# One scan over two channel blocks and two states (1024 columns) in the Mamba phase

## The chip, the cores and the metric
The kernel runs on one core of a Trainium2 chip. The metric is the device time of one execution in microseconds; less is better. TensorE is called PE, VectorE DVE, ScalarE ACT, GpSimd POOL and SyncE SP.

## The reference
A small network over x of 4096 tokens and 256 features: linear attention, a feed-forward block, two Mamba layers and a mixture of experts, each behind a layer norm and added to x. The change lies in the Mamba layers alone. For each of 512 channels (e) and 16 states (n) they compute

```python
delta = softplus(einsum('blr,er->ble', delta, dtw) + dtb)
dA = exp(delta[..., None] * -exp(a_log))
mi = delta[..., None] * Bm[:, :, None, :] * xb[..., None]
def scan_fn(carry, inp):
    h, v = carry
    v = BETA * v + mi_t
    h = dA_t * h + v
    y_t = einsum('ben,bn->be', h, C_t)
```

so a velocity v with the fixed decay 0.6, and a state h with a decay that varies by token, channel and state.

## The kernel before
The phases run one after the other; `mamba_phase` runs once per layer. It cuts the 4096 tokens into 16 pieces of CM = 256 columns. On chip, channels lie on the 128 partitions in KI = 4 blocks (m), tokens on the free axis. A piece's 16 states go by pairs: NG = 2 states (a), NPAIR = 8 pairs (p). One slot is one pair and one block, so a piece has HALF = 32 slots; one pass over them, which also carries the head of the next piece, is called a turn here. A group is two slots: one half of the blocks (2g and 2g+1) of one pair, k = 2p+g, 16 groups per piece.

What the engines do in slot `at` of a turn, each in its own program order:
- PE (`slots`, L1308): `velocity` (L1288) computes v of slot `at`+2 by 8 bf16 matmuls (L1298, L1300) into one of the four PSUM banks VB[m]; it waits until the scans of the slot four earlier have read that bank. `accumulate` (L1275) adds the product of an earlier group into Y with two identity matmuls (L1283). Then come the tail of the piece before (output projection, L1272, slots 7 and 8) and the head of the next (input projection L1213 in slots 28 to 3, L1222, L1229, L1240, transposes of u L1248 in slot 20, carry matmuls L1256 and L1259 in slot 23).
- DVE (`slots`, L1021): `scan` (L1009) runs two scans of 256 columns (L1019), one for each state, with the entering state `hlast` as the scalar start value. Then the tail (in slot 3 four gate operations L1000, which wait for the last accumulations of the piece before; in slot 9 the residual add L1006) and the head (convolutions L965 in slots 1 and 3, six operations each; clamp L973 in slot 13; L977, L982 and delta L984 in slots 16 and 17; Ulo L990 in slot 22; clo L994 in slot 25).
- ACT (`decays`, L1140): dA = exp(rate * delta), two operations of 256 columns per slot, four slots ahead; `keep_last` (L1151) copies the last column of h into `hlast` once per pair; and the head's activations.
- POOL: `product` (L887) multiplies the h of a whole group by C into one of two buffers hc (L895), once `accumulate` has read the buffer; and the head's products: matrices L840, L846, u L877 (slot 18), the gating L885 (slot 3).
- SP moves the carry (chi, clo) of the next piece between its partitions; the velocity of the next piece, issued by PE in slot 30, waits for those DMAs.

Semaphores count scans one by one (`scan_done`), velocities by slot (`v_psum`) and decays one by one (`da_done`). An engine's wait stops all that stands behind it in its order.

## Time and profile before
| | us |
|---|---|
| median of 3 runs | 4340.58 |
| lowest, highest | 4337.49, 4362.33 |
| the profiled execution | 4348.82 |
| its span, first to last instruction | 4347.0 |
| PE busy | 3439.8 (79%) |
| DVE busy | 2853.4 (66%) |
| POOL busy | 2088.3 (48%) |
| ACT busy | 1959.2 (45%) |

Busy times are over the whole span, of which the two Mamba layers take the part from about 1000 to 3577 us. Times inside the execution are counted from the span's start. In rows of the trace "L1019" is a line of the kernel, the arrow goes from what an operation reads to what it writes, and a square bracket gives the idle time of the engine before the row and what ended it. Buffer numbers are left out: m_bank is any of the PSUM banks.

### The profile page before, as it was taken

What the parts mean: (1) busy time and instruction counts of PE and PEld (TensorE: products, weight loads), DVE (VectorE), ACT (ScalarE), POOL (GpSimd) and SP (SyncE); (2) the same over time, 40 slices, a digit from 0 to 9 for tenths busy, and PEclk for the clock granted to TensorE, in tenths of its full rate; (3) what the DMA queues carried; (4) which work ended last, traced back from release to release, by engine and by line L of the source; (5) the groups of instructions that cost most, each with busy time, mean ns of one, the idle gap of its engine ahead of it and who ended that gap; (6) DMA issues with size and microseconds to landing.
All of it is one profiled execution on the core that took longest, in us unless ns stands there. A gap on an engine that the chain in (4) does not pass through costs nothing. (4 is left out here: it accounts for less than half of the span.)

```text
span 4347.0 us, 70779 instructions
## 1 busy us (share of the span) xinstructions
PE 3439.8 (79%) x20348; PEld 2281.5 (52%) x20349; DVE 2853.4 (66%) x4863; ACT 1959.2 (45%) x4196; POOL 2088.3 (48%) x1206
## 2 busy tenths in 40 slices
PE   6888878954888888888874888888888873599980
PEld 4454545633555555555542555555555543488870
DVE  3444442335887888888865887888888867655545
ACT  1212111214666666666634666656666643233320
POOL 0101000012767767676762776767676665422216
PEclk8787877976999999999986999999999995699995
DMA  1000000011221323122221222313222115211113
GB/s 51 0 0 0 0 9 13 0 57 32 68 63 49 79 51 76 51 67 62 51 67 33 63 66 52 78 52 75 55 56 74 51 52 176 87 46 48 46 41 109
DMA packets 151529, 228.95 MB, mean 53 GB/s; under 512 B 25106, under 2 KB 83890, under 8 KB 149556
## 3 DMA queue, kind: packets, MB, share of 16 engines
q1 hardware_dynamic: 143156, 202.30, 17.4%
q0 software_dynamic: 8064, 23.08, 1.8%
q8 instruction: 127, 2.08, 0.2%
q14 instruction: 182, 1.49, 0.1%
HBM read 119.99 MB, written 23.59 MB: 33 GB/s over the span
## 5 line engine op out<-in xcount | busy, mean ns | idle before, releaser
L895 POOL TENSOR_TENSOR m_hc<-m_h,m_Cb 128x1024 f32<-128x1024 f32 x512 | 1212.2, 2370 | 635.2 <-DVE m_h L1019 358.1
L1019 DVE TENSOR_TENSOR_SCAN m_h<-m_dA,m_hlast,m_bank 128x256 f32<-128x256 f32 x2048 | 1348.2, 726 | 143.2 <-PE m_bank L1300 92.4
L1283 PE MATMUL m_bank<-m_hc,ident 128*128 128x512 f32 x2048 | 1145.0, 648 | 85.3 <-POOL m_hc L895 84.7
L1148 ACT ACTIVATE m_dA<-m_delta,m_rate 128x256 f32<-128x256 f32 x2048 | 881.5, 500 | 25.7 <-DVE m_h L1019 23.1
L1298 PE MATMUL m_bank<-m_M,m_U 128*128 128x128 bf16 x4096 | 607.0, 226 | 215.0 <-DVE m_h L1019 175.0
L1298 PEld LDWEIGHTS m_bank<-m_M,m_U 128*128 128x128 bf16 x4096 | 409.9, 101 | 453.0 <-DVE m_h L1019 301.6
L1300 PE MATMUL m_bank<-m_M,m_U 112*128 112x128 bf16 x4096 | 608.2, 226 | 0.0
L1300 PEld LDWEIGHTS m_bank<-m_M,m_U 112*128 112x128 bf16 x4096 | 414.8, 101 | 197.8 <-issue 169.8
L1283 PEld LDWEIGHTS m_bank<-m_hc,ident 128*128 128x128 f32 x2048 | 331.6, 200 | 138.2 <-POOL m_hc L895 102.7
L965 DVE SCALAR_TENSOR_TENSOR m_cv<-m_xpre,m_conv,m_cv 128x256 f32<-128x256 f32 x384 | 344.5, 938 | 23.1 <-ACT m_cv L1085 18.6
L1213 PE MATMUL m_bank<-m_pair,m_in 128*128 128x256 f32 x1024 | 266.5, 386 | 8.3 <-ACT m_cv L1085 4.6
L1962 ACT ACTIVATE x_h<-x_bank,x_b 128x256 f32<-128x256 f32 x320 | 134.1, 470 | 284.7 <-PE x_bank L1908 268.5
L1868 POOL DMA_INDIRECT x_x_in<-xn_rows,r_from_row x80 | 90.9, 1136 | 348.4 <-PE x_bank L1892 300.4
L1213 PEld LDWEIGHTS m_bank<-m_pair,m_in 128*128 128x128 f32 x1024 | 194.0, 193 | 119.9 <-issue 93.7
L108 POOL TENSOR_SCALAR var_eps<-a_mv 128x4 f32<-128x4 f32 x16 | 3.7, 229 | 521.5 <-DVE a_mv L120 521.5
L398 PE MATMUL a_bank<-a_qh,a_phi 128*128 128x512 f32 x256 | 146.2, 706 | 47.4 <-DVE a_qh L233 38.8
L1908 PE MATMUL x_bank<-x_xhi,r_wlo 128*128 128x256 bf16 x640 | 175.6, 274 | 5.9 <-issue 5.9
L1908 PE MATMUL x_bank<-x_xlo,r_whi 128*128 128x256 bf16 x640 | 175.5, 274 | 0.0
L1908 PE MATMUL x_bank<-x_xhi,r_whi 128*128 128x256 bf16 x640 | 175.4, 274 | 0.0
L1921 PE MATMUL x_bank<-r_whi,x_hlo 128*128 x640 | 174.5, 273 | 0.0
L1921 PE MATMUL x_bank<-r_wlo,x_hhi 128*128 x640 | 174.5, 273 | 0.0
L1921 PE MATMUL x_bank<-r_whi,x_hhi 128*128 x640 | 174.5, 273 | 0.0
(273 smaller groups left out, 5534.6 us busy)
## 6 DMA issues: line engine op xcount, KB each, us to landing
m_Cb<-m_c_rows SPq DMA_DIRECT2D x256, 256.0 KB, 3.3
m_M<-m_Mhi SPq DMA_DIRECT2D x128, 256.0 KB, 4.4
m_M<-m_Mlo SPq DMA_DIRECT2D x64, 256.0 KB, 3.7
m_U<-m_Uhi SPq DMA_DIRECT2D x128, 128.0 KB, 3.4
y_rows<-x_y SPq DMA_DIRECT2D x40, 256.0 KB, 2.1
m_U<-m_Ulo SPq DMA_DIRECT2D x64, 128.0 KB, 3.6
g_stage<-in_e_w SPq DMA_DIRECT2D x8, 1024.0 KB, 5.4
o_stage<-in_e_w SPq DMA_DIRECT2D x16, 512.0 KB, 4.0
```

What stands on the lines that cost most here:

```text
L398: nc.tensor.matmul(B[5 + g % 2][:].rearrange("p (h t) -> p h t", h=4), phi[:, KD + g // 2, t], qh[:, 4 * g:4 * g + 4, t], start=True, stop ...
L895: nc.gpsimd.tensor_tensor(hc[:, g].rearrange("p m a t -> p m (a t)"), h[:, p % 2, 2 * g:2 * g + 2].rearrange("p m a t -> p m (a t)"), Cb[: ...
L965: i = nc.vector.scalar_tensor_tensor(cv[:, m, :], xpre[:, m, k:k + CM], conv[:, m, k:k + 1], cv[:, m, :], ALU.mult, ALU.add)
L1019: nc.vector.tensor_tensor_scan(h[:, p % 2, m, a, :], dA[:, p % 2, m, a, :], VB[m][:, a * CM:(a + 1) * CM], hlast[:, NG * p + a, m:m + 1], ...
L1148: nc.scalar.activation(dA[:, p % 2, m, a, :], delta[:, par, m, :], ACT.Exp, scale=rate[:, m, NG * p + a:NG * p + a + 1]).then_inc(s["da_do ...
L1213: last = nc.tensor.matmul((H0, H1)[g % 2][:, m % 2 * CM:(m % 2 + 1) * CM], w_in[:, k, m * P:(m + 1) * P], xT[:, k, :], start=(k == 0), sto ...
L1283: last = nc.tensor.matmul(Y[g][:], net.ident[:], hc[:, g, :, a, :], start=(p == 0 and a == 0), stop=(p == NPAIR - 1 and a == NG - 1))
L1298: nc.tensor.matmul(to, U1[:, par, j, m * P:(m + 1) * P], M1[:, par, j, NG * p:NG * p + NG, :], start=True, stop=False)
L1300: last = nc.tensor.matmul(to, U2[:, par, j, m * P:(m + 1) * P], M2[:, par, j, NG * p:NG * p + NG, :], start=False, stop=True)
L1908: last = nc.tensor.matmul(out, w_part[:, bass.ts(e * WB + kk * KH + m, P)], x_part[:, par, kk, :], start=(kk == 0 and n == 0), stop=(kk == ...
L1921: last = nc.tensor.matmul(YB[par][:, t * D:(t + 1) * D], h_part[:, par, m, t * P:(t + 1) * P], w_part[:, bass.ts(e * (WB // 2) + KD * KH / ...
L1962: last = nc.scalar.activation(h[:, g % 2, m % 2, :], HB[g][:, m % 2 * SLOT:(m % 2 + 1) * SLOT], ACT.Relu, bias=b1[:, bass.ts(e[par] * KH + ...
```

## The change
One scan now covers a group: two channel blocks by two states by 256 columns, 1024 columns of h, of dA and of two PSUM banks, with start value 0. There are 16 scans per turn in place of 64. At the head of each of its four pieces of 256 the decay dA is zero (column 0 is cleared once, and ACT writes columns 1 to 255 only), so that nothing flows over from the piece before; the state that enters, decayed once, is added to the velocity's column 0 instead. For this ACT and POOL compute `first` = exp(rate * delta of column 0) once per piece, POOL `entry` = first * hlast in two halves (slots 5 and 22), and DVE adds four elements per group to the PSUM (`enter`), in the odd slot, ahead of the scan that reads them. The four VB banks become one tensor; PE issues both velocities of a group in the even slot and signals once; the waits count groups.

```diff
-        hlast = sb("hlast", [P, NS, KI])
+        hlast, first, entry = (sb(t, [P, NPAIR, KI, NG]) for t in ("hlast", "first", "entry"))
...
+                nc.gpsimd.memset(dA[:, :, :, :, 0:1], 0.0)
...
                     if at == 28:
                         pool.wait_ge(s["delta_done"], 1 + q + 1)
+                        nc.gpsimd.tensor_tensor(first[:], rate[:].rearrange("p m (r a) -> p r m a", a=NG),
+                                                delta[:, par, :, 0:1].unsqueeze(1).broadcast_to([P, NPAIR, KI, NG]),
+                                                ALU.mult).then_inc(s["first_in"], 1)
                         nc.gpsimd.tensor_tensor(u[:], delta[:, par], xb[:, par], ALU.mult).then_inc(s["u_done"], 1)
...
+                def entries(q, half):
+                    if half == 0:
+                        pool.wait_ge(s["first_done"], 1 + q + 1)
+                    pool.wait_ge(s["hlast_done"], 1 + AHEAD + (q - 1) * NPAIR + (half + 1) * NPAIR // 2)
+                    rows = slice(half * NPAIR // 2, (half + 1) * NPAIR // 2)
+                    nc.gpsimd.tensor_tensor(entry[:, rows], first[:, rows], hlast[:, rows], ALU.mult
+                                            ).then_inc(s["entry_done"], 1)
...
-                def scan(c, at):
...
-                    for a in range(NG):
-                        dve.wait_ge(s["da_done"], 1 + k * NG + a + 1)
-                        nc.vector.tensor_tensor_scan(
-                            h[:, p % 2, m, a, :], dA[:, p % 2, m, a, :], VB[m][:, a * CM:(a + 1) * CM],
-                            hlast[:, NG * p + a, m:m + 1], ALU.mult, ALU.add).then_inc(s["scan_done"], 1)
+                def enter(c, k):
+                    p, g = k // 2, k % 2
+                    heads = VB[:, 2 * g * 512:2 * (g + 1) * 512].rearrange("p (m a t) -> p m a t", m=2, a=NG)[:, :, :, 0]
+                    dve.wait_ge(s["entry_done"], 1 + c * 2 + k // (NS // 2) + 1)
+                    dve.wait_ge(s["v_psum"], 1 + c * NS + k + 1)
+                    nc.vector.tensor_tensor(heads, heads, entry[:, p, 2 * g:2 * g + 2, :], ALU.add
+                                            ).then_inc(s["fix_done"], 1)
+
+                def scan(c, k):
+                    p, g = k // 2, k % 2
+                    flat = lambda t: t[:, p % 2, 2 * g:2 * g + 2].rearrange("p m a t -> p (m a t)")
...
+                    dve.wait_ge(s["fix_done"], 1 + c * NS + k + 1)
+                    nc.vector.tensor_tensor_scan(flat(h), flat(dA), VB[:, 2 * g * 512:2 * (g + 1) * 512],
+                                                 0.0, ALU.mult, ALU.add).then_inc(s["scan_done"], 1)
...
                     for at in range(HALF):
-                        scan(c, at)
+                        k = at // 2
+                        if at % 2 == 0:
+                            scan(c, k)
+                        elif k + 1 < NS:
+                            enter(c, k + 1)
+                        elif more:
+                            enter(c + 1, 0)
                         tail(c, 1 - par, at)
...
+                    if at == 30:
+                        act.wait_ge(s["first_in"], 1 + q + 1)
+                        nc.scalar.activation(first[:], first[:], ACT.Exp).then_inc(s["first_done"], 1)
...
-                    pe.wait_ge(s["scan_done"], 1 + AHEAD + (c * HALF + at - KI + 1) * NG)
+                    if m % 2 == 0:
+                        pe.wait_ge(s["scan_done"], 1 + AHEAD + c * NS + at // 2 - 1)
...
-                        if at + 2 < HALF:
-                            velocity(c, par, at + 2)
-                        elif more:
-                            velocity(c + 1, 1 - par, at + 2 - HALF)
+                        if at % 2 == 0:
+                            for half in range(2):
+                                if at + 2 < HALF:
+                                    velocity(c, par, at + 2 + half)
+                                elif more:
+                                    velocity(c + 1, 1 - par, half)
```

The order on DVE between the two convolutions, slots 2 and 3 of a turn, before (m0_ marks the first Mamba layer, and the scan is listed as a SCALAR_TENSOR_TENSOR): bank2 and bank3 hold the velocities of the group, and the last row is the first gate operation.

```order
L1016 REGISTER_ALU [waits m0_hc_done]
L1018 ISA [waits m0_v_psum]
L1019 SCALAR_TENSOR_TENSOR m0_h<-m0_dA,m0_hlast,m0_bank2 128x256 [waits m0_da_done]
L1018 REGISTER_ALU
L1019 SCALAR_TENSOR_TENSOR m0_h<-m0_dA,m0_hlast,m0_bank2 128x256 [waits m0_da_done]
L1016 REGISTER_ALU
L1018 ISA [waits m0_v_psum]
L1019 SCALAR_TENSOR_TENSOR m0_h<-m0_dA,m0_hlast,m0_bank3 128x256 [waits m0_da_done]
L1018 REGISTER_ALU
L1019 SCALAR_TENSOR_TENSOR m0_h<-m0_dA,m0_hlast,m0_bank3 128x256 [waits m0_da_done]
L998 REGISTER_ALU
L1000 SCALAR_TENSOR_TENSOR m0_u<-m0_xb,m0_skip,m0_bank4 128x256 [waits m0_acc_done]
```

The same place now; vel is the tensor of the four VB banks, and the first row is the last but one operation of the convolution in slot 1.

```order
L987 SCALAR_TENSOR_TENSOR m0_cv<-m0_xpre,m0_conv,m0_cv 128x256 [waits m0_own_dve]
L987 SCALAR_TENSOR_TENSOR m0_cv<-m0_xpre,m0_conv,m0_cv 128x256
L1042 REGISTER_ALU
L1045 ISA [waits m0_hc_done]
L1047 SCALAR_TENSOR_TENSOR m0_h<-m0_dA,m0_vel 128x1024 [waits m0_fix_done,m0_da_done]
L1035 REGISTER_ALU [waits m0_entry_done]
L1036 TENSOR_TENSOR m0_vel<-m0_vel,m0_entry 128x4 [waits m0_v_psum]
L1020 REGISTER_ALU
L1022 SCALAR_TENSOR_TENSOR m0_u<-m0_xb,m0_skip,m0_bank0 128x256 [waits m0_acc_done]
```

Four scans and two waits for velocities have become one scan; the wait for a velocity now stands in front of the four-element add of the next group, which stands ahead of the gate.

The order on PE in slots 5 and 6 before: the velocity into bank3, two accumulations, then the velocity into bank0 alone and an accumulation.

```order
L1294 ISA
L1298 MATMUL m0_bank3<-m0_M1,m0_U1 128x2x64 [waits m0_scan_done]
...
L1282 ISA [waits m0_hc_done]
L1283 MATMUL m0_bank4<-m0_hc,ident 128x512 [waits m0_gate_done]
L1283 MATMUL m0_bank4<-m0_hc,ident 128x512
L1294 ISA
L1298 MATMUL m0_bank0<-m0_M1,m0_U1 128x2x64 [waits m0_scan_done]
L1300 MATMUL m0_bank0<-m0_M2,m0_U2 128x2x64
...
L1280 REGISTER_ALU
L1282 REGISTER_ALU [waits m0_hc_done]
L1283 MATMUL m0_bank5<-m0_hc,ident 128x512 [waits m0_gate_done]
```

The same place now: sixteen matmuls of one pair (its first two shown) behind one wait for a scan.

```order
L1318 ISA [waits m0_hc_done]
L1319 MATMUL m0_bank0<-m0_hc,ident 128x512 [waits m0_gate_done]
L1319 MATMUL m0_bank0<-m0_hc,ident 128x512
L1331 REGISTER_ALU
L1335 MATMUL m0_vel<-m0_M1,m0_U1 128x2x64 [waits m0_scan_done]
L1337 MATMUL m0_vel<-m0_M2,m0_U2 128x2x64
...
L1318 REGISTER_ALU [waits m0_hc_done]
L1319 MATMUL m0_bank1<-m0_hc,ident 128x512 [waits m0_gate_done]
L1319 MATMUL m0_bank1<-m0_hc,ident 128x512
```

Slot 5 has no velocity of its own any more; slot 6 issues both halves before its accumulation, and slot 7's accumulation follows without one between.

## Rows read from the trace of the kernel before

**Rows 1.** Two turns: us, then busy (count) of PE, PEld, DVE, ACT, POOL; clock.
```profile
1514.91:1589.48 74.57, 66.50 (x409) 40.98 (x408) 62.74 (x91) 48.93 (x107) 54.09 (x28) 0.95 0.26 63
1589.48:1664.31 74.83, 66.73 (x409) 40.98 (x407) 62.65 (x91) 48.99 (x107) 54.14 (x28) 0.95 0.26 64
```

**Rows 2.** TensorE in order of time: start, us, engine, line; idle before.
```profile
1585.16 0.23 PE L1298 MATMUL m_bank<-m_M,m_U 128*128 128x128 bf16 x1 [0.37 <-DMA m_U<-m_clo]
...
1589.65 0.22 PE L1298 MATMUL m_bank<-m_M,m_U 128*128 128x128 bf16 x1
...
1590.11 1.08 PE L1283 MATMUL m_bank<-m_hc,ident 128*128 128x512 f32 x2
...
1594.60 1.93 PE L1283 MATMUL m_bank<-m_hc,ident 128*128 128x512 f32 x4
...
1606.26 0.23 PE L1298 MATMUL m_bank<-m_M,m_U 128*128 128x128 bf16 x1 [4.78 <-DVE m_h L1019]
...
1606.92 2.02 PE L1283 MATMUL m_bank<-m_hc,ident 128*128 128x512 f32 x2
...
1635.79 1.12 PE L1283 MATMUL m_bank<-m_hc,ident 128*128 128x512 f32 x2 [2.41 <-POOL m_hc L895]
...
1639.48 0.29 PE L1298 MATMUL m_bank<-m_M,m_U 128*128 128x128 bf16 x1 [0.27 <-DVE m_h L1019]
...
1641.87 1.07 PE L1248 MATMUL m_bank<-ident,m_u 128*128 128x128 f32 x8 [0.32 <-POOL m_u L877]
...
1719.51 1.06 PE L1248 MATMUL m_bank<-ident,m_u 128*128 128x128 f32 x8 [0.84 <-POOL m_u L877]
```

**Rows 3.** Waits of TensorE, whole execution: us in total, times, longest.
```profile
PE m_bank L1298 <- DVE m_h L1019: 175.0, 58, 5.4
...
PE m_bank L1298 <- DMA m_U<-m_clo: 29.4, 23, 3.3
```

**Rows 4.** VectorE in order of time, slots 0 to 4, 18 and 25.
```profile
1586.28 1.38 DVE L1019 TENSOR_TENSOR_SCAN m_h<-m_dA,m_hlast,m_bank 128x256 f32<-128x256 f32 x2 [1.75 <-PE m_bank L1300]
...
1589.48 4.51 DVE L965 SCALAR_TENSOR_TENSOR m_cv<-m_xpre,m_conv,m_cv 128x256 f32<-128x256 f32 x6
1593.91 2.66 DVE L1019 TENSOR_TENSOR_SCAN m_h<-m_dA,m_hlast,m_bank 128x256 f32<-128x256 f32 x4
1596.57 1.66 DVE L1000 SCALAR_TENSOR_TENSOR m_u<-m_xb,m_skip,m_bank 128x256 f32<-128x256 f32 x4
1598.14 6.77 DVE L965 SCALAR_TENSOR_TENSOR m_cv<-m_xpre,m_conv,m_cv 128x256 f32<-128x256 f32 x6
1604.82 2.65 DVE L1019 TENSOR_TENSOR_SCAN m_h<-m_dA,m_hlast,m_bank 128x256 f32<-128x256 f32 x4
...
1638.05 6.48 DVE L1019 TENSOR_TENSOR_SCAN m_h<-m_dA,m_hlast,m_bank 128x256 f32<-128x256 f32 x10
...
1649.62 0.68 DVE L994 TENSOR_TENSOR m_clo<-m_bank,m_chi 64x512 bf16<-64x512 f32 x1
```

**Rows 5.** The two convolutions (L965): ns min/median/max of six operations each.
```profile
L965 DVE SCALAR_TENSOR_TENSOR m_cv<-m_xpre,m_conv,m_cv x6: 473/482/2277, 1589.5 to 1593.5; 128x256 f32<-128x256 f32 x6
...
L965 DVE SCALAR_TENSOR_TENSOR m_cv<-m_xpre,m_conv,m_cv x6: 473/483/2576, 1598.1 to 1604.4; 128x256 f32<-128x256 f32 x6
```

**Rows 6.** GpSimd in order of time, beside the convolutions.
```profile
1589.13 2.35 POOL L895 TENSOR_TENSOR m_hc<-m_h,m_Cb 128x1024 f32<-128x1024 f32 x1 [2.64 <-PE m_bank L1283]
1593.72 2.49 POOL L895 TENSOR_TENSOR m_hc<-m_h,m_Cb 128x1024 f32<-128x1024 f32 x1 [2.24 <-PE m_bank L1283]
1598.40 2.43 POOL L885 TENSOR_TENSOR m_u<-m_u,m_zs 128x1024 f32<-128x1024 f32 x1 [2.20 <-DVE m_u L1000]
```

**Rows 7.** The scan's group: busy, mean ns, idle before it and what ended it.
```profile
L1019 DVE TENSOR_TENSOR_SCAN m_h<-m_dA,m_hlast,m_bank 128x256 f32<-128x256 f32 x2048 | 1348.2, 726 | 143.2 <-PE m_bank L1300 92.4 <-ACT m_dA L1148 45.7 <-POOL m_hc L895 2.2
```

**Rows 8.** Two small VectorE operations with an operand in PSUM.
```profile
L255 DVE TENSOR_SCALAR a_den<-a_bank 128x16 f32<-128x16 f32 x32 | 5.6, 175 | 101.2 <-PE a_bank L416 101.2
...
L1589 DVE TENSOR_TENSOR r_gate<-g_bank,g_bg 128x32 f32<-128x32 f32 x8 | 1.5, 190 | 10.7 <-PE g_bank L1647 10.7
```

More of the change, by code:

```diff
@@ L68, in sb, with banks, bank_run @@
         return ctx.enter_context(self.nc.sbuf_tensor(name, shape, dt))
-    def banks(self, ctx, name):
-        return [ctx.enter_context(self.nc.psum_tensor(f"{name}{i}", [P, 512], F32)) for i in range(8)]
+    def banks(self, ctx, name, n=8):
+        return [ctx.enter_context(self.nc.psum_tensor(f"{name}{i}", [P, 512], F32)) for i in range(n)]
+    def bank_run(self, ctx, name, n):
+        return ctx.enter_context(self.nc.psum_tensor(name, [P, n * 512], F32))
     def own(self, name):
@@ L658 @@
 HALF = 2 * NS
+ENTRY = 22
 NPAIR = NS // NG
@@ L701, in mamba_phase @@
         c_rows = nc.dram_tensor(nm("c_rows"), (2, NS, CM), F32, kind="Internal").ap()
-        banks = net.banks(ctx, nm("bank"))
-        VB, Y, H0, H1 = banks[0:4], banks[4:6], banks[6], banks[7]
+        VB = net.bank_run(ctx, nm("vel"), KI)
+        banks = net.banks(ctx, nm("bank"), 4)
+        Y, H0, H1 = banks[0:2], banks[2], banks[3]
         halves = lambda bank: bank[:].rearrange("p (k t) -> p k t", k=2)
@@ L786, in carry_next @@
                     if c is not None:
-                        sp.wait_ge(s["v_psum"], 1 + (c + 1) * HALF)
+                        sp.wait_ge(s["v_psum"], 1 + (c + 1) * NS)
                     move(par, 0, HIGH + LOW, s["moved_next"])
@@ L885, in tail, with product @@
                         nc.gpsimd.tensor_tensor(u[:], u[:], zs[:, par], ALU.mult).then_inc(s["gated_done"], 1)
-                def product(c, k, next_scan=1):
+                def product(c, k):
                     p, g = k // 2, k % 2
                     at = c * NS + k
-                    pool.wait_ge(s["scan_done"], 1 + AHEAD + (at + 1) * KI + next_scan)
+                    pool.wait_ge(s["scan_done"], 1 + AHEAD + at + 1)
                     pool.wait_ge(s["acc_done"], 1 + AHEAD + at - 1)
@@ L902, in slots @@
                         if k >= 1:
-                            product(c, k - 1, 0)
+                            product(c, k - 1)
                         elif not first:
-                            product(c - 1, NS - 1, 0)
+                            product(c - 1, NS - 1)
                         for at in (2 * k, 2 * k + 1):
                             tail(c, 1 - par, at)
+                            if at == 5:
+                                entries(c, 1)
+                            if more and at == ENTRY:
+                                entries(c + 1, 0)
                             if more:
@@ L916, in _ @@
                     head(1, 1, at)
+                entries(0, 0)
                 pool.wait_ge(s["y_psum"], 1 + 1)
@@ L924, in _ @@
                 slots(NCM - 1, 1, False, False)
-                product(NCM - 1, NS - 1, 0)
+                product(NCM - 1, NS - 1)
                 tail(NCM, 1, 3)
@@ L1038, in _ @@
                     head(1, 1, at)
+                enter(0, 0)
                 with dve.Fori(0, NCM // 2 - 1) as c2:
@@ L1141, in decays @@
                     p, m = at // KI, at % KI
-                    k = c * HALF + at
                     if at == 0:
                         act.wait_ge(s["delta_done"], 1 + c + 1)
+                    if m % 2 == 0:
+                        act.wait_ge(s["scan_done"], 1 + AHEAD + c * NS + at // 2 - 3)
                     for a in range(NG):
-                        act.wait_ge(s["scan_done"], 1 + AHEAD + (k - 2 * KI) * NG + a + 1)
                         act.sem_inc(net.carrier, 1)
-                        nc.scalar.activation(dA[:, p % 2, m, a, :], delta[:, par, m, :], ACT.Exp,
+                        nc.scalar.activation(dA[:, p % 2, m, a, 1:CM], delta[:, par, m, 1:CM], ACT.Exp,
                                              scale=rate[:, m, NG * p + a:NG * p + a + 1]).then_inc(s["da_done"], 1)
                 def keep_last(c, p):
-                    act.wait_ge(s["scan_done"], 1 + AHEAD + (c * NPAIR + p + 1) * KI * NG)
+                    act.wait_ge(s["scan_done"], 1 + AHEAD + (c * NPAIR + p + 1) * 2)
                     act.sem_inc(net.carrier, 1)
-                    nc.scalar.copy(hlast[:, NG * p:NG * p + NG, :], h[:, p % 2, :, :, CM - 1].rearrange("p m a -> p a m")
-                                   ).then_inc(s["hlast_done"], 1)
+                    nc.scalar.copy(hlast[:, p], h[:, p % 2, :, :, CM - 1]).then_inc(s["hlast_done"], 1)
                 def slots(c, par, more, more2, first=False):
@@ L1301, in velocity @@
                                                 M2[:, par, j, NG * p:NG * p + NG, :], start=False, stop=True)
-                    last.then_inc(s["v_psum"], 1)
+                    if m % 2:
+                        last.then_inc(s["v_psum"], 1)
                 def late(c, k, a):
```

14 lines of the change are left out of this document (6 added, 8 removed).

## The prediction

> **What bounds the kernel now.** I read the table by stretches first, then the order of time on TensorE (PE), VectorE (DVE) and GpSimd (POOL) over one turn of the loop (the 32 slots of one piece of 256 columns), then the waits. A turn with its head work takes 74.6 to 74.8 us; in it PE is busy 66.5 to 66.7, DVE 62.7, POOL 54.1 [rows 1]. There are 30 such turns (15 per layer: the last piece of a layer has no next one to prepare), and one is followed here, with PE's slot 0 at 1589.65 [rows 2]. PE runs nearly without a break except at four places: 4.78 us for a scan at 1606.26 (slot 6), 2.4 us for GpSimd's product in slot 18, a few tenths in slot 20 (0.27 for a scan, then 0.32 or in the next turn 0.84 for GpSimd's u), and 0.37 us or more for the carry's DMA in slot 30 [rows 2]. All waits of a velocity for a scan come to 175.0 us in 58, those for the carry to 29.4 us in 23 [rows 3]. So PE's order of work sets the time, and what DVE does counts where PE stands for it.
>
> The large stall is a DVE chain with no gap: convolution (4.51), four scans (2.66), the four gate operations (1.66), convolution (6.77), two scans; PE resumes at 1606.26, 1.44 us after the last two began at 1604.82 [rows 2, 4]. The convolutions are slow for a reason that matters here: five of the first's six operations take 0.48 us and one 2.28, it began at 1589.48 and ended with GpSimd's product (1589.13 to 1591.48). In the second two of six are held, up to 2.58 us, while GpSimd works from 1598.40 on [rows 4 to 6]. The scans, with one operand in PSUM, are not held: mean 726 ns over 2048 [rows 7].
>
> **The wide scan.** Today a scan of 256 columns costs 2.65/4, 0.65 us of DVE's time end to end [rows 4]. No row shows one of 1024. Small DVE operations take 175 and 190 ns [rows 8], so at most about 0.16 of the 0.726 is paid once and 0.566 per 256 columns: 0.16 + 4 x 0.566 = 2.42 us long, 2.35 in a row. That is the value I take. The ends: 4 x 0.726 = 2.9 us (nothing is paid once), and 1.4 us if further columns stream as the gate operation's do (0.40 us apart at 256 columns [rows 4], less 0.16, three times, on 0.65). The four-element add in PSUM is 0.17 us, between nothing beside a wait and the 0.19 of the larger row. DVE per turn: 64 x 0.65 = 41.6 becomes 16 x (2.35 + 0.17) = 40.3, so only 1.3 us less; POOL gains three small operations (0.2 to 0.4 each), ACT one of about 0.2. These are estimates from the small rows.
> The Trainium skill, page "DVE: opcode table, instruction layouts, handler registers and perf-mode slots", section 6 (datapath and trigger behaviour), says that the built-in scan feeds back over a stage and runs at half throughput. No run here shows the wide one; at two cycles per column it would be 2.25 us in a row as an estimate from that page, and the sum below would fall by some 8 us. It speaks against the hope that a wide scan streams like an add.
>
> **Slots 0 to 6: 1.5 us later.** The velocities of a group of four scans are now issued as one pair, in the even slot, and DVE's add for group k+1 stands behind scan k and ahead of the head work of the odd slot. Three effects:
> - The first convolution must now wait for PE's slot 0 instead of slot 31. Slot 0 begins at 1589.65. A velocity's data were used 1.12 us after its start (1585.16 to 1586.28), the second half of the pair takes 0.46 more (1589.65 to 1590.11) [rows 2, 4], so the add starts by 1591.23 and the convolution by 1591.4. Before it started at 1589.48, but its first operation was held until GpSimd ended at 1591.48. So this delay of 1.9 us is hidden: it costs nothing while that product holds the convolution anyway.
> - The scan behind it ends at 1593.91 + 2.35 = 1596.26, the add by 1596.45. The gate operations then need the last two accumulations of the piece before, which PE ends at 1594.60 + 1.93 = 1596.53 [rows 2]; ahead of these now stand six velocity halves instead of five, 0.47 more: 1597.0. Before, the gate began at 1596.57. So +0.47, and the scan's saving here is lost.
> - PE's slot 6 waited for the first half of a group (two scans, 1.44 us from start to PE's start). Now it waits for the whole: 2.42 + 0.05. So +1.03.
> Together S, the end of the large stall, moves by 1.5 us. The stall itself grows from 4.8 to about 6 us. After it PE runs at the lower of its clocks for some 3 us (2.02 us for a pair of accumulations, against 1.08) [rows 2]; I take that as unchanged.
>
> **S to slot 18: nothing.** All PE work from slot 6 to slot 9 is the same in sum, and from there GpSimd's own row of work to the product that slot 18 waits for is in the same order. The wide scans deliver each group before GpSimd asks for it; ACT's decays and SP's move of the next carry now count whole groups, which are done well before either needs them, and GpSimd's two entry products wait for last columns kept several slots earlier. Pairing saves nothing per matmul.
>
> **Slot 20: 0.45 us.** The velocity pair there now waits for a whole scan after delta (+1.03) and is 0.47 longer. The transposes behind it (L1248) had slack of 0.32 in this turn and 0.84 in the next, which was a wait for u [rows 2]; u itself is 0.25 later, since the small product `first` stands ahead of it on GpSimd. So they start 1.2 or 0.7 later; slot 21 gives 0.47 back. Left: 0.7 or 0.2, mean 0.45.
>
> **Slot 30: 0.45 us.** Ulo stood behind ten scans from 1638.05, 6.4 us; now behind three wide ones and three adds, 7.4 us. clo in slot 25 (1649.62 [rows 4]) has an add ahead of it that needs PE's slot 24 and its whole pair, which I put at 0.5 us after chi is ready (the pair's extra 0.46). So the carry leaves about 0.9 later while PE is 0.45 later. The DMA wait of slot 30, present in 23 turns, grows by the rest.
>
> **Sum.** 1.5 + 0.45 + 0.45 = 2.4 us per turn, x 30 = 72 us. The profiled execution took 4348.82 us, its span 4347.0 and 1.8 around it: 4421 after. It was 8.2 us above the median 4340.58, so the prediction for the median is 4340.6 + 72 = 4413. With 2.9 us scans the terms are about 2.0, 0.9 and 0.9: 3.8 x 30 = 114, 4455. With 1.4 us scans they are 0.5 (0.47 + 1.4 - 1.39), 0 and 0: 4356.
>
> **Rivals.**
> (a) *The same time.* The wide scan costs nearly 1.4 us. Then PE's larger waits take the freed DVE time and only the accumulations' 0.47 stays: about 4356. For it: nothing in the trace gives the slope. Against: 726 ns for 256 columns is far above the 476 to 480 ns of other DVE operations of that size.
> (b) *Faster.* The mechanism would be the same fast scan plus a gate that does not wait: if PE reaches the last accumulations early enough, the chain to slot 6 is shorter by 1.3 + 0 (2.66 against 1.4, the last scan equal), Ulo no longer waits (-0.4 at slot 30) and the shorter stall leaves PE less of the low clock, say 0.6 of what it lost. 2.3 x 30 = 69, 4272. It decides from a gate start before 1595.5 in this turn's times; the row of 1594.60 speaks against it, since accumulations there end at 1596.53.
> (c) *Much slower.* The cover of the first convolution is lost. Its six operations then run from 1591.4 at 0.45 us spacing; the last starts at 1593.7, and GpSimd's next product began at 1593.72 [rows 6]. If that one is caught it is held 2.4 us; 0.55 of this hides behind the accumulations, 1.85 stays: (2.4 + 1.85) x 30 = 128, 4468. It needs an add only 0.1 us later than I work out; but the two later turns differ in phase, so it would hardly hit all.
> (d) That the change doesn't do what it says has no price: the order shows 16 wide scans and adds per turn.
>
> **Chances.** Forecast 0.46, (a) 0.28, (b) 0.12, (c) 0.14. The range 4300 to 4465 leaves out (b) and about half of (c); the forecast's own range is 4385 to 4455. A measurement here can tell about 1% from no change. Faster by over 1% (below 4297): 0.12. Within 1%: 0.28. Slower by over 1% (above 4384): 0.60.
>
> **What would show it.** The groups of the scan: 512 at about 2.42 us, with 512 adds at 0.17. The wait of the velocity for the add or scan in slot 6 at 6 us, in 30 turns. The convolution's start about 1.2 us after PE's slot 0, with its end 4.3 us after that slot's start as now. The gate waiting for PE in every turn. DMA waits of slot 30 above 29.4 us in sum. Wrong if scans measure under 2 us, if turns are not longer than 75, if the convolution's last operation is the held one, or if PE's stalls in slots 18 to 30 grow more than that of slot 6.

## The result, and the profile after
The changed kernel took 4397.98 us (median of 4 runs, 4389.73 to 4402.26) beside 4342.68 for the kernel before in the same comparison: 1.0117 times as long, 95% interval 1.0082 to 1.0152. That is 55 us slower; 72 were forecast. The profiled execution's span is 4394.7 us, 47.7 above the 4347.0 before.

The page, its engine line and the groups of the new scan and of the four-element add (count, busy us, mean ns, idle before):

```profile
PE 3449.1 (78%) x20348; PEld 2330.6 (53%) x20349; DVE 2724.0 (62%) x3839; ACT 1961.0 (45%) x4228; POOL 2117.5 (48%) x1304
...
L1047 DVE TENSOR_TENSOR_SCAN m_h<-m_dA,m_vel 128x1024 f32<-128x1024 f32 x512 | 1168.9, 2283 | 50.5 <-DVE m_vel L1036 8.7
...
L1036 DVE TENSOR_TENSOR m_vel<-m_vel,m_entry 128x4 f32<-128x4 f32 x512 | 81.9, 160 | 430.2 <-PE m_vel L1337 428.7
```

VectorE is busy 129 us less than before, and the time still went up: it was not the bound. The wide scan takes 2283 ns where four took 4 x 726 [rows 7].

Two turns of layer 0 (us, busy and count of PE, PEld, DVE, ACT, POOL; clock), to be read beside [rows 1]:

```profile
1540.00:1616.96 76.96, 65.69 (x404) 41.86 (x403) 58.14 (x58) 48.47 (x108) 54.61 (x30) 0.92 0.24 61
1616.96:1693.90 76.94, 66.48 (x415) 42.80 (x416) 59.25 (x60) 49.77 (x111) 55.65 (x31) 0.92 0.24 61
```

PE's work is what it was; the turn is longer by idle time. VectorE in one of these turns, slots 1 to 4, the places of [rows 4]:

```profile
1600.17 0.17 DVE L1036 TENSOR_TENSOR m_vel<-m_vel,m_entry 128x4 f32<-128x4 f32 x1 [1.66 <-PE m_vel L1337]
1600.27 3.11 DVE L987 SCALAR_TENSOR_TENSOR m_cv<-m_xpre,m_conv,m_cv 128x256 f32<-128x256 f32 x6
1603.30 2.28 DVE L1047 TENSOR_TENSOR_SCAN m_h<-m_dA,m_vel 128x1024 f32<-128x1024 f32 x1
1605.49 0.15 DVE L1036 TENSOR_TENSOR m_vel<-m_vel,m_entry 128x4 f32<-128x4 f32 x1
1606.37 1.65 DVE L1022 SCALAR_TENSOR_TENSOR m_u<-m_xb,m_skip,m_bank 128x256 f32<-128x256 f32 x4 [0.72 <-PE m_bank L1319]
1607.94 6.76 DVE L987 SCALAR_TENSOR_TENSOR m_cv<-m_xpre,m_conv,m_cv 128x256 f32<-128x256 f32 x6
1614.62 2.28 DVE L1047 TENSOR_TENSOR_SCAN m_h<-m_dA,m_vel 128x1024 f32<-128x1024 f32 x1
```

And TensorE: slot 0's first velocity, the last accumulations of the piece before, the stalls of slots 6, 18 and 20, and slot 30.

```profile
1599.04 0.22 PE L1335 MATMUL m_vel<-m_M,m_U 128*128 128x128 bf16 x1
...
1604.40 1.93 PE L1319 MATMUL m_bank<-m_hc,ident 128*128 128x512 f32 x4
...
1616.96 0.29 PE L1335 MATMUL m_vel<-m_M,m_U 128*128 128x128 bf16 x1 [6.20 <-DVE m_h L1047]
...
1646.21 2.78 PE L1319 MATMUL m_bank<-m_hc,ident 128*128 128x512 f32 x4 [2.43 <-POOL m_hc L912]
...
1650.82 0.29 PE L1335 MATMUL m_vel<-m_M,m_U 128*128 128x128 bf16 x1 [1.83 <-DVE m_h L1047]
...
1670.77 0.22 PE L1335 MATMUL m_vel<-m_M,m_U 128*128 128x128 bf16 x1
```

The stall of slot 6 is 6.20 us (4.78 before [rows 2]), slot 20 now waits 1.83 for a scan (0.27), and slot 30 waits for no DMA. TensorE's waits over the execution, the counterpart of [rows 3]:

```profile
PE m_vel L1335 <- DVE m_h L1047: 267.5, 66, 6.2
...
PE m_bank L1319 <- POOL m_hc L912: 77.1, 36, 2.4
...
PE m_vel L1335 <- issue: 13.3, 6, 3.0
...
PE m_vel L1335 <- DMA m_U<-m_clo: 6.0, 8, 1.9
```

Waits for scans rose by 92.5 us (175.0 before), those for the carry fell by 23.4 (29.4 before). "issue" is idle time of TensorE that no semaphore explains: 13.3 us in 6 waits, up to 3.0 us long. The kernel before has such breaks too, more of them but shorter:

```profile
PE m_bank L1298 <- issue: 10.1, 8, 1.7
```

The table gives, for each kernel, the time from the first to the last residual add of a layer, and the mean of 12 turns in the middle of it (the same marker). It was read the same way in every profile.

| kernel | layer 0, us | layer 1, us | mean turn, layers 0 and 1 |
|---|---|---|---|
| before | 1178.0 | 1181.1 | 76.25, 76.50 |
| after | 1187.1 | 1219.0 | 76.92, 79.47 |

Of the 47.7 us, 9.1 came in layer 0 and 37.9 in layer 1, though both run the same instructions. In layer 1, five turns stand out with 82.6, 82.4, 81.9, 80.9 and 83.8 us; the others take 76.2 to 78.4. Six passes of a loop over two turns have five jumps back, and each of the five long turns holds one. There (the idle is before the second row):

```profile
2688.33 0.22 PE L1337 MATMUL m_vel<-m_M,m_U 112*128 112x128 bf16 x1
2691.54 0.23 PE L1335 MATMUL m_vel<-m_M,m_U 128*128 128x128 bf16 x1 [2.99 <-issue]
...
2692.45 2.02 PE L1319 MATMUL m_bank<-m_hc,ident 128*128 128x512 f32 x2
2694.26 1.48 PE L1249 MATMUL m_bank<-m_pair,m_in 128*128 128x256 f32 x4
```

TensorE breaks off after six matmuls of slot 0's velocity pair, for 3.0 us. The accumulations behind it take 2.02 instead of 1.07 and the projection 1.48 instead of 1.03: the granted clock of 2691.6 to 2694.3 was 0.53, so near the lower level of 1.2 GHz. Four of the five breaks (2.3 to 3.0 us) were followed by such a stretch (0.50 to 0.67), the fourth, of 2.29 us, by none. The stretches behind the first and the fourth (columns as in the table of turns above; the clock is 0.53 and 1.00):

```profile
2691.60:2694.30 2.70, 2.70 (x13) 1.67 (x14) 1.57 (x5) 2.00 (x6) 0.00 (x0) 0.53 0.12 39
...
3170.80:3173.50 2.70, 2.70 (x17) 1.91 (x18) 1.90 (x6) 2.66 (x7) 0.00 (x0) 1.00 0.27 84
```

### The profile page after: what moved, and what is told of

Read it like the earlier page. It is cut to its first block and busy times, and to the rows that moved or that the text cites. A ratio compares the mean times of both kernels' runs of the same rounds, so it can differ in the third digit from the quotient of the medians.

```text
span 4394.7 us, 66587 instructions
## 1 busy us (share of the span) xinstructions
PE 3449.1 (78%) x20348; PEld 2330.6 (53%) x20349; DVE 2724.0 (62%) x3839; ACT 1961.0 (45%) x4228; POOL 2117.5 (48%) x1304
## 5 line engine op out<-in xcount | busy, mean ns | idle before, releaser
L1047 DVE TENSOR_TENSOR_SCAN m_h<-m_dA,m_vel 128x1024 f32<-128x1024 f32 x512 | 1168.9, 2283 | 50.5 <-DVE m_vel L1036 8.7
L1319 PE MATMUL m_bank<-m_hc,ident 128*128 128x512 f32 x2048 | 1103.7, 650 | 77.4 <-POOL m_hc L912 77.1
L1185 ACT ACTIVATE m_dA<-m_delta,m_rate 128x255 f32<-128x255 f32 x2048 | 881.9, 499 | 27.8 <-DVE m_h L1047 19.3
L1335 PE MATMUL m_vel<-m_M,m_U 128*128 128x128 bf16 x4096 | 563.3, 227 | 287.4 <-DVE m_h L1047 267.5
L1335 PEld LDWEIGHTS m_vel<-m_M,m_U 128*128 128x128 bf16 x4096 | 412.2, 102 | 445.2 <-DVE m_h L1047 338.1
L1337 PE MATMUL m_vel<-m_M,m_U 112*128 112x128 bf16 x4096 | 564.1, 227 | 0.0
L1319 PEld LDWEIGHTS m_bank<-m_hc,ident 128*128 128x128 f32 x2048 | 370.0, 204 | 272.3 <-issue 178.3
L1337 PEld LDWEIGHTS m_vel<-m_M,m_U 112*128 112x128 bf16 x4096 | 417.3, 102 | 79.9 <-issue 68.3
L1036 DVE TENSOR_TENSOR m_vel<-m_vel,m_entry 128x4 f32<-128x4 f32 x512 | 81.9, 160 | 430.2 <-PE m_vel L1337 428.7
L987 DVE SCALAR_TENSOR_TENSOR m_cv<-m_xpre,m_conv,m_cv 128x256 f32<-128x256 f32 x384 | 303.4, 831 | 22.6 <-ACT m_cv L1119 18.1
L1948 PE MATMUL x_bank<-x_xhi,r_whi 128*128 128x256 bf16 x640 | 175.0, 273 | 0.0
L1948 PE MATMUL x_bank<-x_xlo,r_whi 128*128 128x256 bf16 x640 | 175.0, 273 | 0.0
```

The source lines that it names most:

```text
L987: i = nc.vector.scalar_tensor_tensor(cv[:, m, :], xpre[:, m, k:k + CM], conv[:, m, k:k + 1], cv[:, m, :], ALU.mult, ALU.add)
L1047: nc.vector.tensor_tensor_scan(flat(h), flat(dA), VB[:, 2 * g * 512:2 * (g + 1) * 512], 0.0, ALU.mult, ALU.add).then_inc(s["scan_done"], 1)
L1185: nc.scalar.activation(dA[:, p % 2, m, a, 1:CM], delta[:, par, m, 1:CM], ACT.Exp, scale=rate[:, m, NG * p + a:NG * p + a + 1]).then_inc(s[ ...
L1319: last = nc.tensor.matmul(Y[g][:], net.ident[:], hc[:, g, :, a, :], start=(p == 0 and a == 0), stop=(p == NPAIR - 1 and a == NG - 1))
L1335: nc.tensor.matmul(to, U1[:, par, j, m * P:(m + 1) * P], M1[:, par, j, NG * p:NG * p + NG, :], start=True, stop=False)
L1337: last = nc.tensor.matmul(to, U2[:, par, j, m * P:(m + 1) * P], M2[:, par, j, NG * p:NG * p + NG, :], start=False, stop=True)
```

## The experiments
Times of the kernel before in the three comparisons: 4349.55 (first four kernels), 4345.31 (next four), 4345.29 (last four). Ratios are to it, with 95% intervals.

**1. The add of group 1 behind the first convolution** (changed kernel).

```diff
                         if at % 2 == 0:
                             scan(c, k)
+                        elif at == 1:
+                            pass
                         elif k + 1 < NS:
...
                             head(c + 2, par, at + OFF - HALF)
+                        if at == 1:
+                            enter(c, 1)
```

> The changed kernel with one thing moved: the four-element add for group 1 stands behind the first convolution (slot 1) instead of ahead of it, so that the convolution no longer waits for the velocity that PE issues in slot 0. Theory A (the placement of the add exposes DVE to PE's slot 0; in the first Mamba layer this is hidden, in the second PE's break of 2.3 to 3.0 us at the loop's edge falls into that slot and goes straight into the large stall): the first layer stays at 76.9 us a turn, the second falls from 79.2 to about 77.2, so about 28 us less in all, near 4370. Theory B (the size of the scan alone sets the loss; the second layer's extra time comes from something else): no change, 4398, with the long turns of the second layer still above 82 us.

Measured 4397.68 us, 1.0115 (1.0087 to 1.0142). Layer 0 is unchanged (mean turn 76.92, layer 1187.1 us), so the delayed start of the first convolution costs nothing there, as the prediction had it: GpSimd's product covers it, and the gate waits for TensorE's accumulations in any case. Layer 1 was expected to fall by 28 us and fell by 8 (1219.0 to 1210.9, mean turn 78.78): its breaks are still there (2.3 to 2.8 us), and of what they cost only these 8 us hang on the add's place. The medians don't show them.

**2. Only the pairs and the coarse wait** (kernel before, narrow scans, no add).

```diff
-                    pe.wait_ge(s["scan_done"], 1 + AHEAD + (c * HALF + at - KI + 1) * NG)
+                    if m % 2 == 0:
+                        pe.wait_ge(s["scan_done"], 1 + AHEAD + (c * HALF + at - KI + 2) * NG)
...
-                        if at + 2 < HALF:
-                            velocity(c, par, at + 2)
-                        elif more:
-                            velocity(c + 1, 1 - par, at + 2 - HALF)
+                        if at % 2 == 0:
+                            for half in range(2):
+                                if at + 2 < HALF:
+                                    velocity(c, par, at + 2 + half)
+                                elif more:
+                                    velocity(c + 1, 1 - par, half)
```

> The kernel before with only PE's part of the change: both velocities of a group issued in the even slot behind one wait for all four scans of the group two earlier. The scans stay 256 columns wide and there is no add. Theory A (the loss in slot 6 comes from the coarser wait of PE): the large stall ends after four scans instead of two, 1.3 us later, and the gate waits 0.47 longer, so turns of about 76.25 + 1.3 to 1.8 and 40 to 50 us more than before, near 4385. Theory B (the loss comes from the wide scan or its add on DVE): no change against the kernel before, 4343.

Measured 4400.87 us, 1.0131 (1.0098 to 1.0164); turns of 78.46 in both layers.

```profile
PE m_bank L1299 <- DVE m_h L1019: 303.8, 96, 6.6
```

The waits for scans are larger than with the wide scan (267.5), and a turn is 2.2 us (layer 0) longer than before. The loss is TensorE's new order and wait, the two together; the wide scan with its add gives 1.5 us of it back (78.46 against 76.92). This kernel has no "issue" break ahead of a velocity. That its time comes out so near the changed kernel's is a coincidence: it loses more in every turn and nothing at the breaks.

**3 and 4. The second convolution later on VectorE.** From slot 3 to 4 in the changed kernel:

```diff
-                    if at in (11, 13):
+                    if at in (11, 14):
```

> The changed kernel with the second convolution moved from slot 3 to slot 4 on DVE, behind the wide scan of group 2. Theory A (PE's stall of 6.2 us is the DVE chain gate, convolution, scan, and PE has no other work then): PE goes on with slot 6 at once, and the convolution lies beside it; what follows is a shorter wait of slot 7 for the convolution's product (L1258). About 4 us less per turn, 30 turns, so about 4280; the stall of the velocity for a scan in slot 6 falls under 1 us. Theory B (DVE is simply short of time in these slots and the stall only moves to slot 8): less than 1 us per turn, above 4368.

and to slot 5 in the kernel before:

```diff
-                    if at in (11, 13):
-                        g = (at - 11) // 2
+                    if at in (11, 15):
+                        g = (at - 11) // 4
```

> The kernel before with the second convolution moved from slot 3 to slot 5 on DVE, behind the four scans of group 2. Under theory A of the run with the convolution in slot 4 the same gain comes without the wide scan: the stall of 4.8 us goes, part of it comes back in slot 7; about 3 us per turn and 4250. If the wide scan is worth anything once the chain is broken, the changed kernel with its convolution moved is the faster of the two; if both stay 50 us apart, the granularity of PE's waits costs the same in any order.

Measured 4235.04 us, 0.9735 (0.9708 to 0.9762), and 4208.43 us, 0.9671 (0.9643 to 0.9699), both some 40 us better than expected. So the chain of [rows 4] (convolution, scans, gate, convolution, scan) was what made the large stall. With the second convolution behind the scan that slot 6 waits for, turns fall to 71.9 us, and in layer 0 the two kernels are equal (71.87 and 71.84). The 27 us between them are again layer 1: 73.91 against 71.62. The second is the fastest kernel of this study, and beats both.

**5 and 6. Moving the code.** Three, and five, repeats of layer 1's first velocity, ahead of its first turn: the same values into the same bank, so that all code behind lies further on in TensorE's instruction memory. The edit for three (for five, 6 in place of 4):

```diff
-                velocity(0, 0, 0)
+                for _ in range(4 if layer else 1):
+                    velocity(0, 0, 0)
                 velocity(0, 0, 1)
```

> The changed kernel, with three repeats of the first velocity (24 matmuls, the same values into the same bank) on TensorE ahead of layer 1's first turn. They cost about 1.5 us once and shift everything behind them in TensorE's instruction memory. Theory A: the 2.3 to 3.0 us breaks in the middle of slot 0's velocity pair at the head of layer 1's loop come from where that code lies; they vanish or change size, layer 1's mean turn falls from 79.5 towards layer 0's 76.9, and the time from 4398 to about 4365. Theory B: the breaks come from the work around them (a semaphore, DVE's add): same turns, 4399 to 4400.

> As the kernel with three repeats, but with five (40 matmuls). Theory A: the breaks differ from those with three repeats, since the code lies elsewhere again; between 4363 and 4402, and the time goes with the sum of the breaks. Theory B: the same as with three, 4399 to 4401.

Measured 4368.31 us, 1.0052 (1.0035 to 1.0069), and 4370.91 us, 1.0051 (1.0032 to 1.0069), so 30 and 27 us less than the changed kernel by 24 or 40 matmuls *more*. Layer 1 now takes 1188.1 and 1187.6 us, like layer 0 (1187.2 in both), and the breaks are gone. I had expected three and five repeats to give different breaks; both give none. The profile has a witness: a DMA queue of the kind "instruction". In layer 1 (2450 to 3400 us) of the changed kernel (packets, MB, share):

```profile
q8 instruction: 52, 0.85, 0.4%
```

and of the kernel with three repeats:

```profile
q8 instruction: 9, 0.15, 0.1%
```

Over the execution it is 100 packets against 55, of 16.4 KB each: 45 more, nine for each of the five jumps back. The queue is not named after an engine; since its extra packets come at TensorE's jumps, I take it for TensorE's. So TensorE loads its loop anew at each of these jumps, and keeps it once the code lies elsewhere. Layer 0 of the changed kernel keeps it (15 packets in 1150 to 2250 us, none in 1355 to 2130). Loading goes with the repeats here and not with the length of a turn: experiments 1, 3 and 8, without repeats, have 100 packets like the changed kernel at layer 1 turns of 78.8, 73.9 and 83.0 us, and experiments 7, 9, 10 and 11, with them, all have 55 at turns of 71.7 to 76.9. The kernel of experiment 2 has 55 as well.

The place is not all of it. The kernel before has 127 packets, 72 above 55, or nine for each of eight of its ten jumps. In layer 0 its first two jumps load nothing (no packet in 1355 to 1655 us), and the next three load nine each; this is the stretch of the third, 1655 to 1810 us:

```profile
q8 instruction: 9, 0.15, 0.5%
```

The kernel of experiment 4 has the same TensorE program in the same place, and loads at the first, third and fifth jump of layer 0 and at two of layer 1. What decides between them is open. The price differs as well: at those eight jumps the kernel before takes 5.6 to 6.4 us from slot 30 to the next slot 0, where other turns take 4.5, which comes to 11 us in all. The Trainium skill, page "Advanced Engine Details and Errata", section ISA Cache, gives TensorE 128 KB in lines of 16 KB (256 instructions). The packets' size agrees. Eight such lines, an estimate from that page, against the nine packets seen per jump could explain why a shift matters; no run here shows the capacity.

**7. Both: the convolution in slot 4, and three repeats.** The two edits above together.

> The changed kernel with the second convolution in slot 4 of a turn, and three repeats of layer 1's first velocity. Theory A: layer 1's turns fall from 73.9 to layer 0's 71.9, which is the whole distance of 26.6 us to the kernel before with its convolution moved: about 4208. If the breaks with three repeats stay or grow, the changed kernel with three repeats shows the same. Theory B: 4235 to 4237.

Measured 4218.27 us, 0.9689 (0.9664 to 0.9715); turns 71.88 and 71.66, layer 1 1113.5 us (1141.1 without the repeats). The two Mamba layers together take 2230.3 us, exactly as in the kernel of experiment 4, yet the median is 10 us above that one's and above what was expected. What differs lies in the phases ahead (the first residual add came at 1094.2 against 1083.1 us); over all profiles it came between 1079 and 1099 us, with the code there unchanged. So a difference of some 10 us between medians of this study can come from outside the change, and the time of the two layers is the sharper measure: layer 0 took 1187.1 or 1187.2 us in the changed kernel and in experiments 1, 5 and 6.

**8. Wide scans, but one velocity per slot on TensorE.**

```diff
-                        if at % 2 == 0:
-                            for half in range(2):
-                                if at + 2 < HALF:
-                                    velocity(c, par, at + 2 + half)
-                                elif more:
-                                    velocity(c + 1, 1 - par, half)
+                        if at + 2 < HALF:
+                            velocity(c, par, at + 2)
+                        elif more:
+                            velocity(c + 1, 1 - par, at + 2 - HALF)
```

> The changed kernel (wide scans, add), but TensorE issues each velocity in its own slot again, one half per slot; only the even one waits for a scan. Theory A (the doubled velocity ahead of TensorE's other work is a price of its own, 0.47 us at the gate and at slot 20): layer 0's turns fall from 76.9 to about 76.2, unless the add in slot 1 now waits for TensorE's slot 1, which puts the first convolution about 1 us later and shows it caught by GpSimd's next product: then about 78. Theory B (only the wait for a whole group costs): turns at 76.9 and the stall of slot 6 at 6.2 us. I hold the later convolution for the likelier: about 4425.

Measured 4501.13 us, 1.0343 (1.0318 to 1.0369); turns of 80.34 and 83.03, more than I expected. VectorE and, below, GpSimd at that place:

```profile
1632.68 0.17 DVE L1036 TENSOR_TENSOR m_vel<-m_vel,m_entry 128x4 f32<-128x4 f32 x1 [1.71 <-PE m_vel L1337]
1632.79 4.82 DVE L987 SCALAR_TENSOR_TENSOR m_cv<-m_xpre,m_conv,m_cv 128x256 f32<-128x256 f32 x6
```

```profile
1633.85 2.56 POOL L912 TENSOR_TENSOR m_hc<-m_h,m_Cb 128x1024 f32<-128x1024 f32 x1 [2.25 <-PE m_bank L1319]
```

The add waits for slot 1's velocity, the convolution begins 3.0 us behind PE's slot 0 velocity (here at 1629.78) and not 1.2, and GpSimd's next product catches it: one operation lasts 2585 ns, the other five about 484. The stall of slot 6 becomes 7.60 us. This is rival (c) of the prediction, and the pair in the even slot keeps the changed kernel clear of it, though barely. There GpSimd's next product was

```profile
1603.05 2.55 POOL L912 TENSOR_TENSOR m_hc<-m_h,m_Cb 128x1024 f32<-128x1024 f32 x1 [2.19 <-PE m_bank L1319]
```

while the convolution of 1600.27 ended at 1603.38: its last operation, of about 0.48 us, had begun 0.15 us ahead of that product. The Trainium skill, page "SBUF — State Buffer", section "SBUF: two separate sides", says that a VectorE operation with two inputs in SBUF and a GpSimd one that reads SBUF take one port pair by turns, each for a whole instruction; the row agrees, and so do the scans, which have an input in PSUM: all 512 of the changed kernel took 2266 to 2289 ns.

**9. The second convolution in slot 5, three repeats** (edits as in 4 and 5, on the changed kernel).

> The changed kernel with three repeats of layer 1's first velocity and the second convolution in slot 5. In slot 4 it left a wait of 4.1 us at most and 52 us in sum for a scan, turns of 71.9 and 71.7, and 4218. Theory A: those waits are hidden or paid elsewhere (GpSimd sets the turn then): 71.6 to 71.9 again, 4205 to 4220, no better than the kernel before with its convolution there (4208). Theory B: the wait still costs; with it gone a turn takes about 70.5: 4175 to 4185.

Measured 4217.12 us, 0.9695 (0.9674 to 0.9716); turns 71.88 and 71.97: as in slot 4. TensorE's waits:

```profile
PE m_bank L1319 <- POOL m_hc L912: 121.4, 67, 2.4
...
PE m_vel L1335 <- DVE m_h L1047: 72.6, 36, 4.1
PE m_bank L1258 <- ACT m_xb L1129: 54.1, 32, 2.8
```

The waits for a scan even grew (52.3 us in slot 4), and the turn did not follow them. Waits for GpSimd's products are 121.4 us, as with the convolution in slot 4 (120.6), against 77.1 in the changed kernel; in the kernel of experiment 4 they are 131.5, while its waits for scans are only 28.5. Two kernels with so different waits for VectorE and the same turn fit theory A, GpSimd's row of products setting it; that was not tried by a faster GpSimd.

**10. clo one slot later** (changed kernel, three repeats).

```diff
-                    if at == 35:
+                    if at == 36:
```

> The changed kernel with three repeats of layer 1's first velocity, and clo one slot later, behind a wide scan (2.3 us). The kernel with the repeats alone took 4368, with 3.6 us of DMA waits at the carry. Theory A: clo's own DMAs stand behind six of chi, which stand behind others in SyncE's queue, so clo has 4.7 us of slack: the same time, 4366 to 4371. Theory B (the prediction's step for slot 30: the carry leaves when clo is done): 2.3 us more of DMA wait in each of 30 turns, 4430 to 4437.

Measured 4365.80 us, 1.0052 (1.0033 to 1.0070): nothing. VectorE finishes clo, and SyncE's queue issues the carry:

```profile
1658.28 0.66 DVE L1016 TENSOR_TENSOR m_clo<-m_bank,m_chi 64x512 bf16<-64x512 f32 x1
```

```profile
1656.92 0.50 SPq L743 DMA_DIRECT2D m_Cb<-m_c_rows  x1
1657.47 3.73 SPq L778 DMA_DIRECT2D m_U<-m_chi  x6
1661.24 1.85 SPq L778 DMA_DIRECT2D m_U<-m_clo  x3
```

Even 2.3 us later, clo is done at 1658.94, 2.3 us before its DMAs leave. They stand behind six of chi, and those behind other transfers.

**11. The last accumulations ahead of the pair in slot 2** (changed kernel, three repeats).

```diff
+                        if at == 2:
+                            late(c, 1, 0)
+                            late(c, 1, 1)
                         if at % 2 == 0:
                             for half in range(2):
...
-                        elif at == 2:
-                            late(c, 1, 0)
-                            late(c, 1, 1)
```

and on VectorE `enter(c, 2)` behind the gate operations of slot 3, since that add would else wait for the later pair.

> The changed kernel with three repeats of layer 1's first velocity; in slot 2 TensorE issues the last accumulations ahead of its velocity pair, and VectorE adds for group 2 behind the gate operations. Theory A (the pair ahead of the accumulations costs the gate its wait of 0.72 us): gate, second convolution and slot 6 come about 0.7 us earlier, 4368 - 30 x 0.7 = 4347. Theory B: the gate's wait is paid back by the add, or the convolution meets GpSimd elsewhere: 4368.

Measured 4346.03 us (10 runs), 1.0004 (0.9992 to 1.0016): no difference from the kernel before, and 22 us less than the changed kernel with repeats; 21 were expected. Turns 76.19 and 76.20; the two layers take 2348.3 us, 27 less than with the repeats alone and 10.8 less than in the kernel before (2359.1), though the medians are equal. The first residual add came 7.6 us later than in that kernel's profile. The scan, the gate, now without a wait, and the add behind it:

```profile
1602.84 2.28 DVE L1047 TENSOR_TENSOR_SCAN m_h<-m_dA,m_vel 128x1024 f32<-128x1024 f32 x1
1605.03 1.63 DVE L1022 SCALAR_TENSOR_TENSOR m_u<-m_xb,m_skip,m_bank 128x256 f32<-128x256 f32 x4
1606.58 0.16 DVE L1036 TENSOR_TENSOR m_vel<-m_vel,m_entry 128x4 f32<-128x4 f32 x1
```

The gate's waits for accumulations fell from 35.3 us (the kernel with the repeats) to 13.9, and the stall of slot 6 from 6.20 to 5.4.

**12. The kernel before with three repeats, in both layers.** The same shift (without the signal of the repeats).

> The kernel before, with three repeats of the first velocity in both layers. Its breaks of 0.9 to 1.7 us at the loop's head, 4.3 us in sum in layer 0 and 5.8 in layer 1, are of the same kind as those of the changed kernel. Theory A (they come from where the code lies): they change; without them its turns fall by about 0.5 us, to 75.7 to 75.9, and the time to about 4330. The distance to the changed kernel with repeats is then 1.0 to 1.2 us per turn. Theory B: the same time as before, 4343 to 4350.

Measured 4355.73 us (10 runs), 1.0019 (1.0005 to 1.0033): slightly slower, not faster. Its instruction queue has 146 packets (127 in the kernel before, 55 where no loop is loaded anew), so it loads at all ten jumps now in place of eight; the "issue" breaks got shorter (6.1 us in 11 against 10.1 in 8) and turns longer (76.49 and 76.81). The direction I had wrong, and neither breaks nor packets alone measure the price. A kernel before that never reloads its loop was not run; with one, the change's own price would come out larger than the 0.5% of experiment 5. Estimated from the rows: 2359.1 less the 11 us at its eight jumps is 2348 us for the two layers, against 2375.3 in experiment 5, so 27 us or 0.9 per turn.

## Why the prediction came out as it did
Slower was right, and 55 us against 72 is within its range, but the sum has the right size by luck: the change's own turns cost well under half of the forecast, and a term that it doesn't contain makes up for it. By the two layers, 47 us longer in the profiles (2359.1 to 2406.1): 31 us are the reloading of layer 1's loop (experiments 5 and 6). The other 16 are what TensorE's coarse wait and new order cost beyond what the wide scan gives back, less some 11 us that the kernel before loses to reloading of its own; without those they would be 27 by the estimate above. Putting the last accumulations ahead of the velocity pair takes 27 back (experiment 11). The medians give 55, 30 and 22 for the whole, the reloading and the swap.

- **The wide scan.** 2.42 us and 0.17 for the add were taken, 2.28 and 0.16 measured. The slope from two kinds of small operation was good to 6%. The estimate from the Trainium skill, page "DVE: opcode table, instruction layouts, handler registers and perf-mode slots", section 6, 2.25 in a row, was nearer: 2.19 from its start to the add's in the rows above. Rival (a), a scan of 1.4 us, and with it the fast scan of rival (b), fell on the first row.
- **Slots 0 to 6, +1.5.** Measured +1.31 (PE's slot 0 to the end of its stall: 17.92 against 16.61), and in every part as worked out: the convolution began 1.2 us and ended 4.3 us after PE's slot 0; the gate waited for accumulations and began 0.41 later after PE's slot 0 (0.47 forecast); from the start of the scan to PE's slot 6 takes 2.34 us against 1.44, so 0.90 more (1.03). Experiment 1 shows the cover of the convolution, experiment 11 the price of the pair ahead of the accumulations (0.7 us per turn), experiment 2 pair and group wait together.
- **Slot 20, +0.45.** Mis-sized. From the stall's end to the transposes of u takes 37.5 us against 36.1 (means of the middle twelve turns of layer 0). That is 1.4 us later, or 0.9 once slot 21 gives 0.47 back, twice the term. The two turns that I read are among the shortest: the middle twelve have a mean of 76.25 us, not 74.6 to 74.8 (so the sign "not longer than 75" could not have told anything), and their wait for a scan in slot 20 has a mean of 0.8 us, not 0.27.
- **Slot 30, +0.45.** Wrong, and with the wrong sign. The step said that the carry leaves later because Ulo and clo stand behind wide scans. (Its 7.4 us for three scans and adds should be 7.6 by its own values; the term would be 0.6.) The DMAs wait in SyncE's queue, not for clo: experiment 10 delays clo by a slot at no cost. TensorE, late by slot 20's wait, then finds the carry landed: its DMA waits fell from 29.4 to 6.0 us, 0.8 per turn *gained*.
- **What is left for a turn.** In layer 0 the middle twelve turns grew by 0.67 us each (76.25 to 76.92), not 2.4. By stretches of TensorE, cut at the starts of its velocities, that is +1.3 (slot 0 to 6) +1.4 (to the transposes of u) -1.5 (to slot 30) -0.5 (to the next slot 0). Of the 1.5, 0.5 are slot 21 and 0.5 the DMA waits of this layer, and the rest I have not placed; 0.4 of the last 0.5 are breaks at jumps that the kernel before has in this layer and the changed one has not. Had both layers gone like this one, the change would have cost some 18 us, a quarter of the forecast: the layer grew by 9.1 us in all, and its last two turns, with less or no head work, even became 3.2 us shorter (65.9 and 46.7 to 63.7 and 45.7), which I had at nothing.
- **Rival (c)** didn't happen in the changed kernel, but is real: experiment 8 shows it at a turn of 80.3 us. I had put the distance to it at 0.1 us; the rows of the changed kernel show 0.15. That all 30 turns kept clear of it, where I gave it 14 in 100, was a matter of these tenths.

## What to carry to other kernels
Widening an operation on an engine that isn't the bound buys only what the chain to the bound gets; its coarser waits and the work pulled ahead in the bound engine's order are paid in full, so order that engine's work by who waits for it (experiment 11 took back 22 us of the median by moving two accumulations, and one add on VectorE). Before merging operations in a chain, see whether one member can leave it: moving one convolution by two slots took 3.3% off the kernel before. And when two copies of the same loop take different times, compare the instruction queue's packets before explaining the difference by the work. Then look for what the loading costs: nine packets at a jump cost the kernel before about 1.4 us, the changed one about 6.

## What the runs showed of the hardware that I had not expected
- A loop of two turns on TensorE was at some jumps back loaded anew, with nine packets of 16.4 KB, and at others kept, with none. 24 matmuls of code ahead of it turned all five jumps of layer 1 of the changed kernel from the one to the other; in the kernel before, one layer has jumps of both kinds in the same place. In layer 1 of the changed kernel the loading cost 31 us over five jumps (1219.0 against 1188.1), more than the breaks' own 13.3 us. Part of the rest is the stretch at half the clock that followed four of the five; the accumulations and the projection of the rows above lost 1.4 us in it. Another 8 us are the add that hangs VectorE's chain on slot 0 (experiment 1).
- A scan of 1024 columns takes 2283 ns and one of 256 takes 726, so 0.52 us per further 256 columns and, as an estimate from these two, 0.21 once. (The narrow ones take their start value from memory, the wide one has the constant 0; that difference was not tried by itself.)
